# The shared expert's blocks in another order, its last steps between and behind the second wave's, and the final norms of the first three blocks block by block

## The chip, the cores and the metric

The kernel runs on one core of a Trainium2 chip. The metric is the device time of one execution in microseconds (us). Five engines work side by side, each through its own list of instructions in a fixed order: PE (TensorE, matmuls and transposes into PSUM), DVE (VectorE), ACT (ScalarE), POOL (GpSimd, which here also issues the indirect DMAs) and SP (SyncE, which issues most other DMAs). They wait for each other by semaphores only.

## What is computed

One post-norm transformer layer on 2048 tokens of width 128: causal attention with 16 heads, a layer norm, then a mixture of eight experts of which each token takes one, with one shared expert that all tokens take, and a second layer norm.

```python
x = layernorm(x + attention(x))            # 2048 tokens, D = 128
logits = x @ router_w.T                    # 8 experts
top_idx, score = argmax(logits), sigmoid(max(logits))
xs = x * score
h = silu(xs @ gate[e]) * (xs @ up[e])      # FF = 256, e = top_idx of the token
moe_out = h @ down[e]
sh = silu(x @ shared_gate) * (x @ shared_up) @ shared_down
out = layernorm(x + moe_out + sh)
```

## The kernel before

The tokens are 4 blocks of 512, each 4 tiles of 128. All engines walk through one list, `plan`, and each picks out of it what is its own, so one position in the list sets the order on every engine. The first 500 us are attention and are the same in both kernels. The list behind it is `moe`, built in L286 to L327.

The experts work in two waves: wave 0 is blocks 0 to 2 (19 sorted tiles, k = 0 to 18), wave 1 is block 3 (11 sorted tiles, k = 19 to 29). For a wave, `route` scores the tokens (PE L1352, then a chain of DVE instructions L1039 to L1060 that ends with the scaled tokens `xs`, which SP stores at L655). POOL sums the one-hot rows (`hot_before`, L789). `positions` (PE L1382 to L1385, DVE L1095 to L1122) finds each token's slot, `order` (PE L1393, DVE L1128) turns that into the list of tokens of each sorted tile. Then, tile by tile: `gather` (POOL L803, indirect DMA), `sorted_in` (PE L1401, a transpose, and its copy, in wave 0 on DVE L1134, in wave 1 on ACT L917), `gate_up` (PE L1410, ACT L929, DVE L1146 and L1148), `hid_turn` (PE L1419, ACT L936), `expert_out` (PE L1427, its copy on DVE L1141 in wave 0 and on ACT L923 in wave 1, and the store by SP at L662). The steps of several tiles are staggered: `gate_up` of a tile stands three tiles ahead of its `hid_turn`.

When all tiles of a wave are stored, `return` brings the rows back to the order of the tokens: four indirect DMAs of POOL (L816) for each block. The first `return` of a wave (blocks 0 and 3) waits until the wave's last store has landed, and all of POOL's later work, `hot_before` for block 3 among it, waits behind it.

The shared expert has for each block two steps `shared` (b, f), one for each half of its 256 hidden columns (PE L1362, four records of 512 columns; ACT L910; DVE L1067 and L1071), and one `shared_out` b (PE L1370, 16 records; DVE L1078 adds into `x_sb`). I call the PE work of either one unit. A `shared` takes two PSUM banks, (0, 1) or (2, 3), and the same four banks serve `gate_up`. These steps are the `filler`: `fill(n)` puts n of them between others, by the table `FILL`.

The second norm of block b is `add2`, `stats2`, `aggr2` (DVE L1156, L951, L957 and L959), `rstd2` (POOL, a power, L824), `norm2` (DVE L962, and a store of 256 KB by SP at L666). Block 3 does it tile by tile: `last_moments` (DVE L1173, L951, L957, L959, then POOL L828), `last_norm` (DVE L962, store of 64 KB at L671).

Before the change, the list from the route of block 3 on reads: `expert_out` 18, `route` 3, `shared` (0,0), (0,1), (1,0), `shared_out` 0, `shared` (1,1), `return` 1, `positions` 1, `shared` (2,0), `shared_out` 1, `shared` (2,1), `order` 1, `shared` (3,0), `shared_out` 2, `shared` (3,1), wave 1 with `shared_out` 3, `return` 2 and the moments of blocks 0 to 2 in between, one `rstd2` for all twelve tiles, `return` 3, `norm2` 0, 1, 2, and the four last tiles.

Of the kernel before, what the change touches and what calls it, by code (L numbers as in the profile page):

```python
# [11 lines left out]
ALU = mybir.AluOpType  # L12
# [3 lines left out]
P = 128  # L16
# [26 lines left out]
GATHER_AHEAD = 4  # L43
FILL = (1, 3, 5, 3, 1)

SHARED_OUT_AT = 11
RETURN_AT = 11
MOMENTS_AT = 9

# [172 lines left out]
def block_kernel(nc, x, Wq, bq, Wk, bk, Wv, bv, Wo, bo, router_w, w_gate, w_up, w_down,  # L222
# [62 lines left out]
    moe = []  # L285

    shared = [("shared", n // 2, n % 2) for n in range(2 * NB)]
    for b in range(NB):
        shared.insert(3 * b + 3, ("shared_out", b))
    mine = [it for it in shared if it[0:2] == ("shared", NB - 1)]  # L290
    before_mine = shared.index(mine[0])
    filler = first_wave + [[it] for it in shared[:before_mine]]
# [7 lines left out]
    for t in range(T0, NT + 3):  # L300
# [12 lines left out]
    moe.append(("order", 1))  # L313
    fill(len(filler) - 1)

    between = [(SHARED_OUT_AT, filler.pop()[0]), (RETURN_AT, ("return", 2))] + [
        (MOMENTS_AT + (3 * b + n) // 2, (kind, b)) for b in range(NB - 1) for n, kind in enumerate(("add2", "stats2", "aggr2"))]
# [9 lines left out]
    plan = plan + moe  # L327


# [45 lines left out]
    with ctx:  # L375
# [218 lines left out]
        def _(sp):  # L594
# [43 lines left out]
            for it in plan:  # L638
# [18 lines left out]
                elif it[0] == "expert_out":  # L657
                    k = it[1]
                    kept, n = of_wave(expert_out_kept, k)
                    sp.wait_ge(kept, n + 1)  # L660
                    row = (k - sorted_tiles[wave_of(k)][0]) * P
                    sp.dma_start(sorted_dram[wave_of(k)][row:row + P, :], x_out[:, k % 4, :]).then_inc(expert_out_stored[k % 4], 16)  # L662
                elif it[0] == "norm2":
                    b = it[1]
                    sp.wait_ge(y_ready, b + 1)
# [10 lines left out]
        def _(pool):  # L676
# [43 lines left out]
            for it in plan:  # L720
# [112 lines left out]
        def _(act):  # L833
# [13 lines left out]
            for it in plan:  # L847
# [56 lines left out]
                elif kind == "shared":  # L904
                    _, b, f = it
                    r = b * FC + f
                    act.wait_ge(shared_made, r + 1)
# [32 lines left out]
        def _(dve):  # L940
# [25 lines left out]
            for it in plan:  # L966
# [95 lines left out]
                elif kind == "shared":  # L1062
                    _, b, f = it
                    r = b * FC + f
                    dve.wait_ge(shared_tanh, r + 1)
# [7 lines left out]
                elif kind == "shared_out":  # L1073

                    b = it[1]
                    dve.wait_ge(shared_out_made, b + 1)
                    so_far = x_sb[:, TPB * b:TPB * b + TPB, :].rearrange("p t d -> p (t d)")
# [72 lines left out]
                elif kind == "add2":  # L1150
                    b = it[1]
                    mine = slice(TPB * b, TPB * (b + 1))
                    for t in range(TPB * b, TPB * (b + 1)):
                        dve.wait_ge(returned[t], 16)
                    dve.wait_ge(shared_added, b + 1)
                    link(dve.tensor_tensor(x_sb[:, mine, :], x_sb[:, mine, :], yg[:, mine, :], ALU.add))  # L1156
# [5 lines left out]
                elif kind == "norm2":  # L1162
                    b = it[1]
                    dve.wait_ge(rstd2_ready, 1)
                    for t in range(TPB * b, TPB * b + TPB):
                        last = normalised(moments2[:, t, :], rstd2[:, t:t + 1], y_out[:, t, :], x_sb[:, t, :])
                    last.then_inc(y_ready, 1)
                elif kind == "last_moments":

                    T0 = it[1]  # L1170
                    dve.wait_ge(returned[T0], 16)
                    dve.wait_ge(shared_added, NB)
                    link(dve.tensor_tensor(x_sb[:, T0, :], x_sb[:, T0, :], yg[:, T0, :], ALU.add))  # L1173
# [9 lines left out]
        def _(pe):  # L1183
# [9 lines left out]
            def wait_bank(it):  # L1193

                for last in held_before[it]:
# [5 lines left out]
                            "scores": scores_read, "gate_up": expert_hid_ready, "shared": shared_ready}[last[0]]  # L1201
                    count = {"shared": FC * last[1] + last[-1], "q_in": 2 * last[1], "k_in": 2 * last[1] + 1}.get(last[0], last[1])
                    if last[0] in ("sorted_in", "expert_out"):
# [9 lines left out]
            for it in plan:  # L1213
# [141 lines left out]
                elif kind == "shared":  # L1355
                    _, b, f = it
                    r = b * FC + f
                    wait_bank(it)
# [5 lines left out]
                elif kind == "shared_out":  # L1364
                    b = it[1]
                    wait_bank(it)
                    pe.wait_ge(shared_ready, FC * (b + 1))
                    for t in range(TPB):
                        for f in range(FC):
                            last = mm(bank(it)[:, t * P:(t + 1) * P], hid[:, (FC * b + f) % 4, t * P:(t + 1) * P],  # L1370
                                      wd[:, E, f, :], start=f == 0, stop=f == FC - 1)
# [86 lines left out]
```

## Time and profile before

| what | value |
|---|---|
| median of 3 runs | 598.13 us (597.97 to 601.04) |
| the profiled execution | 595.15 us |
| its span, first to last instruction | 593.4 us |
| PE, DVE, ACT, POOL busy | 89%, 77%, 62%, 24% of the span |
| attention ends, PE's last work on the experts ends | 497 us, 577.5 us |

The profile is of one execution, which is 2.98 us below the median of the runs. Times below are counted from the start of its span. An engine's busy share is an average over stages; the change lies wholly behind 526 us, so only that stretch is read closely.

### The profile page before, as it was taken

How to read it: one execution, taken by the hardware profiler on the slowest of the kernel's cores; microseconds unless marked ns; L12 is line 12 of the kernel's file. 1: busy time of each engine (PE TensorE's matmuls, PEld its weight loads, DVE VectorE, ACT ScalarE, POOL GpSimd, SP SyncE). 2: the span in 40 equal slices, each digit the busy share in tenths (PEclk: the TensorE clock that was granted, in tenths of full speed). 3: DMA queues.
4: the chain of work that ended last, by engine and by line, in shares of the span. 5: the costliest groups of instructions: out<-in, count | busy, mean ns of one | idle time of the engine just before them, and what ended most of it. 6: DMA issues, size and time to landing. Idle time of an engine off the chain costs nothing.

```text
span 593.4 us, 14002 instructions
## 1 busy us (share of the span) xinstructions
PE 529.2 (89%) x5257; PEld 218.2 (37%) x5257; DVE 454.6 (77%) x765; ACT 365.1 (62%) x805; POOL 143.2 (24%) x268
## 2 busy tenths in 40 slices
PE   5487899899798999989999999999998999998880
PEld 3243333333333333333333333333324225654460
DVE  4777999899876789888888879879854425777673
ACT  3035676467477666778787877777787984331450
POOL 4633311211201111010101002002013156224744
PEclk9669999899989999999999999999999999999995
DMA  6341002501000420001001000000001012211233
GB/s 152 106 111 54 2 3 58 143 17 31 1 28 2 121 68 2 30 1 29 2 1 29 2 9 21 2 3 2 1 2 36 24 33 56 44 57 34 48 66 93
DMA packets 28882, 22.60 MB, mean 38 GB/s; under 512 B 3528, under 2 KB 28048, under 8 KB 28816
## 3 DMA queue, kind: packets, MB, share of 16 engines
q1 hardware_dynamic: 26848, 18.43, 11.0%
q0 software_dynamic: 1536, 3.15, 3.1%
q8 instruction: 43, 0.70, 0.5%
q14 instruction: 23, 0.19, 0.1%
q10 hardware_dynamic: 432, 0.13, 0.1%
HBM read 8.00 MB, written 4.06 MB: 20 GB/s over the span
## 4 chain that ended last, share of the span: by engine, by line
PE 64%; DVE 12%; issue 6%; ACT 5%; POOL 5%; SPq 4%; DMA 2%; POOLq 0%; DVEq 0%; ACTq 0%
PE out_ps L1319 22%; PE ring_ps L1299 18%; PE score_ps L1263 10%; DVE part_max L1001 6%; SPq L620 3%; ACT probs L876 3%; PE score_ps L1410 3%; POOL probs L736 2%; PE ring_ps L1330 2%; PE ring_ps L1427 1%; PE score_ps L1299 1%; PE score_ps L1270 1%; POOL k_stack L816 1%; PE score_ps L1362 1%; ACT oT L890 1%
## 5 line engine op out<-in xcount | busy, mean ns | idle before, releaser
L1001 DVE TENSOR_REDUCE part_max<-score_ps 128x2 f32<-128x1024 f32 (+3 forms) x320 | 326.1, 1060 | 46.3 <-PE score_ps L1263 27.8
L876 ACT ACTIVATE probs<-ring_ps 128x512 f32<-128x512 f32 (+3 forms) x608 | 289.9, 531 | 113.8 <-PE ring_ps L1299 112.3
L1299 PE MATMUL ring_ps<-q_stack,k_stack 64*128 64x512 bf16 (+3 forms) x1216 | 179.1, 350 | 8.7 <-ACT probs L876 5.5
L1319 PE MATMUL out_ps<-probs,v_aug 128*32 128x256 f32 (+3 forms) x2144 | 174.1, 396 | 11.8 <-POOL probs L736 9.8
L1263 PE MATMUL score_ps<-k_stack,q_stack 64*128 64x512 bf16 (+3 forms) x640 | 119.8, 361 | 13.1 <-DVE part_max L1001 6.6
L1299 PEld LDWEIGHTS ring_ps<-q_stack,k_stack 64*128 64x128 bf16 x1216 | 54.0, 94 | 74.8 <-ACT probs L876 44.1
L736 POOL TENSOR_SCALAR_AFFINE_SELECT probs<-probs 128x512 f32<-128x512 f32 x64 | 40.7, 637 | 161.8 <-ACT probs L876 161.7
L1319 PEld LDWEIGHTS out_ps<-probs,v_aug 128*32 128x32 f32 x2144 | 43.0, 108 | 99.1 <-ACT probs L876 42.0
L1263 PEld LDWEIGHTS score_ps<-k_stack,q_stack 64*128 64x128 bf16 x640 | 34.0, 94 | 88.6 <-issue 41.3
L747 POOL CAST max_parts<-row_max 128x16 bf16<-128x16 f32 x48 | 9.6, 200 | 124.4 <-DVE row_max L1009 122.4
L803 POOL DMA_INDIRECT qk_parts<-xs_dram,q_stack x30 | 30.7, 1024 | 25.5 <-DVE q_stack L1128 17.7
L1270 PE MATMUL score_ps<-mask_wide,ident_wide 64*128 64x64 bf16 (+1 forms) x512 | 36.1, 215 | 0.0
L1410 PE MATMUL score_ps<-w_gu,qk_parts 128*128 x60 | 31.8, 613 | 0.0
L1270 PEld LDWEIGHTS score_ps<-mask_wide,ident_wide 64*128 64x128 bf16 x512 | 27.1, 100 | 10.7 <-issue 2.0
L757 POOL TENSOR_TENSOR rstd<-rstd,minus_half 128x1 f32<-128x1 f32 x16 | 8.9, 556 | 89.1 <-DVE rstd L959 89.1
L929 ACT ACTIVATE qk_parts<-score_ps 128x256 f32<-128x256 f32 x30 | 11.5, 384 | 28.5 <-PE score_ps L1410 27.9
L1146 DVE SCALAR_TENSOR_TENSOR qk_parts<-qk_parts,score_ps 128x256 f32<-128x256 f32 x30 | 12.6, 419 | 15.1 <-ACT qk_parts L929 14.9
L883 ACT ACTIVATE max_rows<-ring_ps 12x512 bf16<-12x512 f32 x15 | 8.7, 579 | 21.3 <-PE ring_ps L1278 21.2
L816 POOL DMA_INDIRECT k_stack<-sorted_dram,q_stack x16 | 16.8, 1049 | 15.4 <-DMA sorted_dram<-q_stack 10.7
L1427 PE MATMUL ring_ps<-wd,q_stack 128*128 x120 | 19.3, 284 | 0.2
L876 ACT ACTIVATE probs<-score_ps 128x512 f32<-128x512 f32 (+3 forms) x32 | 16.3, 544 | 1.6 <-PE ring_ps L1299 1.1
L1427 PEld LDWEIGHTS ring_ps<-wd,q_stack 128*128 128x128 f32 x120 | 15.7, 191 | 1.5 <-issue 0.8
(180 smaller groups left out, 403.6 us busy)
## 6 DMA issues: line engine op xcount, KB each, us to landing
q_stack<-qk_parts SPq DMA_DIRECT2D x36, 128.0 KB, 2.4
k_stack<-qk_parts SPq DMA_DIRECT2D x36, 128.0 KB, 2.4
sorted_dram<-q_stack SPq DMA_DIRECT2D x30, 64.0 KB, 1.5
x_sb<-in_L_attn_x_dram SPq DMA_DIRECT2D x4, 256.0 KB, 5.1
w_gu<-n_L_ffn_expert_gate_dram SPq DMA_DIRECT2D x8, 128.0 KB, 2.1
w_gu<-in_L_ffn_expert_up_dram SPq DMA_DIRECT2D x8, 128.0 KB, 2.2
wd<-n_L_ffn_expert_down_dram SPq DMA_DIRECT2D x8, 128.0 KB, 2.3
xs_dram<-qk_f SPq DMA_DIRECT2D x4, 256.0 KB, 2.3
```

Of the source, the lines that this page charges most:

```text
L620: sp.dma_start(to[p:P:HD, at, MAIN, :, :], parts).then_inc((q_stacked, k_stacked)[side][b], 16)
L736: pool.affine_select(out=square, in_=square, compare_op=ALU.is_ge, fill=0.0, base=0, pattern=[[0, 4], [1, P]], channel_multiplier=-1).then ...
L803: pool.indirect_dma_start(out=xg[:, k % 8, :], out_offset=None, in_=xs_dram[0:P * tiles[w][1], :], in_offset=bass.IndirectOffsetOnAxis(ap= ...
L816: pool.indirect_dma_start(out=yg[:, t, :], out_offset=None, in_=sorted_dram[w][:, :], in_offset=bass.IndirectOffsetOnAxis(ap=slot_i[:, t:t ...
L876: act.activation(probs[:, u % RING, 0:w], bank(("probs", u))[:, 0:w], ACT.Exp, scale=SCALE).then_inc(probs_ready, 1)
L1001: dve.tensor_reduce(out=part_max[:, s % 2, t, 2 * hp:2 * hp + 2, c], in_=score_ps[:, m % 2, :, 0:w], axis=AX.X, op=ALU.max).then_inc(score ...
L1263: last = mm(score_ps[:, m % 2, x, 0:w], q_stack[half, B % 2, MAIN, hh, t * P:(t + 1) * P], k_stack[half, c, MAIN, hh, 0:w], start=True, st ...
L1270: last = mm(score_ps[:, m % 2, x, w - P + skip:w], ident_wide[half, 64 + at:64 + at + P], mask_wide[half, at + skip:at + P], start=False, ...
L1299: last = mm(bank(unit)[:, 0:w], k_stack[half, j // TPB, rows, hh, keys], q_stack[half, B % 2, rows, hh, skip:BLK], start=rows == MAIN, sto ...
L1319: last = mm(out_ps[at:at + 32, lo:hi], v_aug[:, j, h * VC:h * VC + 32], probs[:, (4 * k + i) % RING, lo - skip:hi - skip], start=j == 0 an ...
L1410: mm(bank(it), xgT[:, k % 4, :], w_gu[:, bass.ds(e, 1), :].rearrange("p a n -> p (a n)"), start=True, stop=True).then_inc(gate_up_made, 1)
L1427: last = mm(bank(it)[:, 0:D], x_hidT[:, k % 2, f * P:(f + 1) * P], wd[:, bass.ds(e, 1), f, :].rearrange("p a n -> p (a n)"), start=f == 0, ...
```

## The change

Four things are changed in the list; what each instruction does stays the same.

- The shared expert's blocks go in the order 1, 2, 3, 0 (`SHARED`), each as `shared`, `shared`, `shared_out`. Three of its steps are put between the experts of wave 1 (`SHARED_AT`: `shared_out` 3 behind step 5, `shared` (0,0) behind step 7, `shared` (0,1) behind step 9), and `shared_out` 0 stands behind the last `expert_out`.
- `FILL` is (1, 2, 3, 3, 1) in place of (1, 3, 5, 3, 1).
- The moments of blocks 1 and 2 lie between the experts, later than before (`MOMENTS_AT`), each has a `rstd2` of its own, and their `norm2` stand between the last experts (`NORMS_AT`).
- Block 0's `add2`, `stats2`, `aggr2` and `rstd2` stand behind `return` 3, its `norm2` between the last tiles.

The waits count in the new order: `SHARED.index(b)` and `NORMED.index(b)` stand where b stood.

```diff
-FILL = (1, 3, 5, 3, 1)
-SHARED_OUT_AT = 11
+FILL = (1, 2, 3, 3, 1)
+SHARED = (1, 2, 3, 0)
+SHARED_AT = (5, 7, 9)
 RETURN_AT = 11
-MOMENTS_AT = 9
+MOMENTS_AT = (10, 13)
+NORMS_AT = 16
...
-    shared = [("shared", n // 2, n % 2) for n in range(2 * NB)]
-    for b in range(NB):
-        shared.insert(3 * b + 3, ("shared_out", b))
...
+    shared = [it for b in SHARED for it in [("shared", b, f) for f in range(FC)] + [("shared_out", b)]]
+    before_mine = shared.index(("shared", NB - 1, 0))
...
-    fill(len(filler) - 1)
...
+    fill(len(filler) - 1 - len(SHARED_AT))
...
+    between = [(at, filler.pop(0)[0]) for at in SHARED_AT] + [(RETURN_AT, ("return", 2))]
+    between += [(MOMENTS_AT[b - 1] + n // 2, (kind, b)) for b in (1, 2) for n, kind in enumerate(("add2", "stats2", "aggr2"))]
+    between += [(NORMS_AT, ("rstd2", b)) for b in (1, 2)] + [(NORMS_AT + b, ("norm2", b)) for b in (1, 2)]
...
-    moe += [("rstd2",), ("return", NB - 1)] + [("norm2", b) for b in range(NB - 1)]
+    moe += [filler.pop(0)[0], ("return", NB - 1), ("add2", 0), ("stats2", 0), ("aggr2", 0), ("rstd2", 0)]
...
         moe.append(("last_moments", T0))
+        if T0 == NT - TPB + 1:
+            moe.append(("norm2", 0))
...
                 elif kind == "rstd2":
-                    n = NT - TPB
-                    pool.wait_ge(var2_ready, NB - 1)
-                    pool.tensor_tensor(rstd2[:, 0:n], rstd2[:, 0:n], minus_half[:, 0:n], ALU.pow).then_inc(rstd2_ready, 1)
+                    b = it[1]
+                    mine = slice(TPB * b, TPB * (b + 1))
+                    pool.wait_ge(var2_ready, NORMED.index(b) + 1)
+                    pool.tensor_tensor(rstd2[:, mine], rstd2[:, mine], minus_half[:, 0:TPB], ALU.pow).then_inc(rstd2_ready, 1)
```

In the changed file lines L1039 to L1173 of DVE stand 7 lines lower, L1352 of PE 7, L1370 to L1427 8, those of POOL and SP 6 (L824 and L828 7).

PE, behind the last tiles of wave 0, before (`rT` is the route, `w_gu` with `xT` or `qk_f` is a `shared` step, `wd,k_stack` a `shared_out`, `hot` the positions, `q_stack` alone the order):

```order
L1352 MATMUL ring_ps<-rT,qk_f 128x8 x4
L1362 MATMUL score_ps<-xT,w_gu 128x512 x6
L1370 MATMUL ring_ps<-wd,k_stack 128x128 x8
L1362 MATMUL score_ps<-xT,w_gu 128x512 x2
L1382 MATMUL ring_ps<-hot,q_stack 128x32
L1383 MATMUL ring_ps<-hot_before,q_stack 128x32
L1385 MATMUL ring_ps<-hot_before,q_stack 128x8
L1362 MATMUL score_ps<-qk_f,w_gu 128x512 x2
L1370 MATMUL ring_ps<-wd,k_stack 128x128 x8
L1362 MATMUL score_ps<-qk_f,w_gu 128x512 x2
L1393 MATMUL ring_ps<-q_stack 128x11 x4
```

and of the change:

```order
L1359 MATMUL ring_ps<-rT,qk_f 128x8 x4
L1435 ISA
L1435 MATMUL ring_ps<-wd,q_stack 128x128
L1435 ISA
L1435 MATMUL ring_ps<-wd,q_stack 128x128
L1369 MATMUL score_ps<-xT,w_gu 128x512 x4
L1390 MATMUL ring_ps<-hot,q_stack 128x32
L1391 MATMUL ring_ps<-hot_before,q_stack 128x32
L1393 MATMUL ring_ps<-hot_before,q_stack 128x8
L1378 MATMUL ring_ps<-wd,k_stack 128x128 x8
L1369 MATMUL score_ps<-qk_f,w_gu 128x512 x4
L1401 MATMUL ring_ps<-q_stack 128x11 x4
```

The route now stands ahead of `expert_out` 18, and two units instead of five stand between the route and the positions.

DVE, the same place, before (`q_stack<-ring_ps` is the copy of an `expert_out`, L1039 to L1060 the route):

```order
L1141 TENSOR_SCALAR q_stack<-ring_ps 128x128 x4
L1039 COPY logits<-ring_ps 128x32
L1043 TENSOR_REDUCE top<-logits 128x4
L1047 TENSOR_TENSOR logits<-logits,top 128x32
L1050 TENSOR_TENSOR logits<-logits,order 128x32
L1052 TENSOR_REDUCE best<-logits 128x4
L1053 TENSOR_TENSOR hot<-logits,best 128x32
L1058 TENSOR_SCALAR score<-score 128x4
L1060 TENSOR_SCALAR qk_f<-x_sb,score 128x128 x4
L1067 SCALAR_TENSOR_TENSOR k_stack<-k_stack,score_ps 128x512
```

and of the change:

```order
L1148 TENSOR_SCALAR q_stack<-ring_ps 128x128 x3
L1046 COPY logits<-ring_ps 128x32
L1050 TENSOR_REDUCE top<-logits 128x4
L1054 TENSOR_TENSOR logits<-logits,top 128x32
L1057 TENSOR_TENSOR logits<-logits,order 128x32
L1059 TENSOR_REDUCE best<-logits 128x4
L1060 TENSOR_TENSOR hot<-logits,best 128x32
L1065 TENSOR_SCALAR score<-score 128x4
L1067 TENSOR_SCALAR qk_f<-x_sb,score 128x128 x4
L1148 TENSOR_SCALAR q_stack<-ring_ps 128x128
L1074 SCALAR_TENSOR_TENSOR k_stack<-k_stack,score_ps 128x512
```

The copy of `expert_out` 18, the last of wave 0, now stands behind the whole route.

POOL, from the first `return` to the end, before (`k_stack<-sorted_dram` is a `return`, `qk_parts<-xs_dram` the gathers, `minus_half` the powers):

```order
L816 DMA k_stack<-sorted_dram,q_stack 128x128 x4
L789 TENSOR_TENSOR hot_before<-hot_before,hot 128x8 x4
L816 DMA k_stack<-sorted_dram,q_stack 128x128 x4
L803 DMA qk_parts<-xs_dram,q_stack 128x128 x11
L816 DMA k_stack<-sorted_dram,q_stack 128x128 x4
L824 TENSOR_TENSOR k_stack<-k_stack,minus_half 128x12
L816 DMA k_stack<-sorted_dram,q_stack 128x128 x4
L828 TENSOR_TENSOR k_stack<-k_stack,minus_half 128x1 x4
```

and of the change:

```order
L822 DMA k_stack<-sorted_dram,q_stack 128x128 x4
L795 TENSOR_TENSOR hot_before<-hot_before,hot 128x8 x4
L822 DMA k_stack<-sorted_dram,q_stack 128x128 x4
L809 DMA qk_parts<-xs_dram,q_stack 128x128 x11
L822 DMA k_stack<-sorted_dram,q_stack 128x128 x4
L831 TENSOR_TENSOR k_stack<-k_stack,minus_half 128x4 x2
L822 DMA k_stack<-sorted_dram,q_stack 128x128 x4
L831 TENSOR_TENSOR k_stack<-k_stack,minus_half 128x4
L835 TENSOR_TENSOR k_stack<-k_stack,minus_half 128x1 x4
```

One power of four columns now stands between the last `return` and the powers of the last four tiles; in the list of SP the 256 KB stores of blocks 1 and 2 now stand between the stores of the last sorted tiles, that of block 2 ahead of the last one's.

## Rows read from the trace of the kernel before

**Rows 1.** Windows: stretch, its us; busy us (x instructions) by engine; clock, DMA, GB/s.

```profile
560.00:570.00 10.00, 10.00 (x62) 7.32 (x61) 8.03 (x30) 5.45 (x20) 7.37 (x7) 1.00 0.51 75
```

**Rows 2.** Timeline of POOL: start us, us, line, operation, [idle before, releaser].

```profile
531.43 1.12 POOL L816 DMA_INDIRECT k_stack<-sorted_dram,q_stack  x1 [6.71 <-DMA sorted_dram<-q_stack]
...
536.51 1.06 POOL L789 TENSOR_TENSOR hot_before<-hot_before,hot 128x8 bf16<-128x8 bf16 x4
```

**Rows 3.** Timeline of DVE, route, positions and order of wave 1.

```profile
528.64 0.29 DVE L1141 TENSOR_SCALAR q_stack<-ring_ps 128x128 f32<-128x128 f32 x1 [0.35 <-PE ring_ps L1427]
...
530.93 0.87 DVE L1060 TENSOR_SCALAR qk_f<-x_sb,score 128x128 f32<-128x128 f32 x4
...
540.89 0.16 DVE L1095 COPY q_stack<-ring_ps 128x8 f32<-128x8 f32 x1
...
547.74 0.69 DVE L1071 TENSOR_TENSOR k_stack<-k_stack,score_ps 128x512 f32<-128x512 f32 x1
548.34 0.16 DVE L1128 CAST q_stack<-ring_ps 128x11 int32<-128x11 f32 x1
```

**Rows 4.** Timeline of PE, units of the shared expert and wave 1's first transpose.

```profile
529.25 3.68 PE L1362 MATMUL score_ps<-xT,w_gu 128*128 128x512 f32 x8
...
535.17 2.01 PE L1370 MATMUL ring_ps<-wd,k_stack 128*128 128x128 f32 x16
...
548.57 2.02 PE L1370 MATMUL ring_ps<-wd,k_stack 128*128 128x128 f32 x16
...
552.39 0.30 PE L1401 MATMUL ring_ps<-ident,qk_parts 128*128 128x128 f32 x1
```

**Rows 5.** Timeline of PE, its longest idle time, near the start.

```profile
22.46 0.29 PE L1263 MATMUL score_ps<-k_stack,q_stack 64*128 64x128 bf16 x2 [5.92 <-DMA k_stack<-qk_parts]
```

**Rows 6.** Windows around that idle time (columns as in rows 1).

```profile
20.00:21.00 1.00, 0.00 (x0) 0.00 (x0) 1.00 (x5) 0.00 (x0) 0.62 (x1) 0.60 0.82 209
...
24.00:36.00 12.00, 8.28 (x82) 3.77 (x78) 11.17 (x15) 0.59 (x1) 7.57 (x21) 0.50 0.01 2
36.00:40.00 4.00, 3.65 (x31) 1.99 (x33) 1.91 (x5) 2.17 (x4) 1.16 (x6) 0.50 0.67 177
40.00:41.00 1.00, 1.00 (x12) 0.61 (x9) 0.68 (x2) 0.87 (x2) 0.52 (x1) 0.66 0.71 206
```

**Rows 7.** Timeline of PE, wave 1: transposes of two tiles, the last outputs.

```profile
567.91 0.27 PE L1401 MATMUL ring_ps<-ident,qk_parts 128*128 128x128 f32 x1
...
569.54 0.27 PE L1401 MATMUL ring_ps<-ident,qk_parts 128*128 128x128 f32 x1
...
576.00 1.49 PE L1427 MATMUL ring_ps<-wd,q_stack 128*128 x8
```

**Rows 8.** Timeline of DVE, the second norm.

```profile
571.00 0.69 DVE L1156 TENSOR_TENSOR x_sb<-x_sb,k_stack 128x512 f32<-128x512 f32 x1 [1.64 <-DMA k_stack<-sorted_dram,q_stack]
...
576.44 3.17 DVE L962 TENSOR_SCALAR k_stack<-x_sb,k_stack 128x128 f32<-128x128 f32 x12 [0.87 <-POOL k_stack L824]
583.29 0.29 DVE L1173 TENSOR_TENSOR x_sb<-x_sb,k_stack 128x128 f32<-128x128 f32 x1 [3.69 <-DMA k_stack<-sorted_dram,q_stack]
...
589.21 0.35 DVE L962 TENSOR_SCALAR k_stack<-x_sb,k_stack 128x128 f32<-128x128 f32 x1 [0.44 <-POOL k_stack L828]
```

**Rows 9.** Timeline of ACT, its last instruction.

```profile
577.53 0.28 ACT L923 ACTIVATE q_stack<-ring_ps 128x128 f32<-128x128 f32 x1 [0.51 <-PE ring_ps L1427]
```

**Rows 10.** Timeline of SP, the stores of blocks 0 to 2.

```profile
578.30 1.71 SPq L666 DMA_DIRECT2D out_dram<-k_stack  x3
```

**Rows 11.** DMA issues behind 500 us: KB each, median us to landing.

```profile
out_dram<-k_stack SPq DMA_DIRECT2D x3, 256.0 KB, 2.8
```

**Rows 12.** Timeline of POOL, powers and the last block's return.

```profile
574.09 2.31 POOL L824 TENSOR_TENSOR k_stack<-k_stack,minus_half 128x12 f32<-128x12 f32 x1 [4.89 <-DVE k_stack L959]
580.37 1.07 POOL L816 DMA_INDIRECT k_stack<-sorted_dram,q_stack  x1 [3.97 <-DMA sorted_dram<-q_stack]
...
585.42 1.10 POOL L828 TENSOR_TENSOR k_stack<-k_stack,minus_half 128x1 f32<-128x1 f32 x2
```

More of the change, by code:

```diff
@@ L313, in block_kernel @@
     moe.append(("order", 1))
-    fill(len(filler) - 1)
-    between = [(SHARED_OUT_AT, filler.pop()[0]), (RETURN_AT, ("return", 2))] + [
-        (MOMENTS_AT + (3 * b + n) // 2, (kind, b)) for b in range(NB - 1) for n, kind in enumerate(("add2", "stats2", "aggr2"))]
+    fill(len(filler) - 1 - len(SHARED_AT))
+    between = [(at, filler.pop(0)[0]) for at in SHARED_AT] + [(RETURN_AT, ("return", 2))]
+    between += [(MOMENTS_AT[b - 1] + n // 2, (kind, b)) for b in (1, 2) for n, kind in enumerate(("add2", "stats2", "aggr2"))]
+    between += [(NORMS_AT, ("rstd2", b)) for b in (1, 2)] + [(NORMS_AT + b, ("norm2", b)) for b in (1, 2)]
     for n, step in enumerate(experts(1)):
@@ L320, in block_kernel @@
         moe += [it for at, it in between if at == n]
-    moe += [("rstd2",), ("return", NB - 1)] + [("norm2", b) for b in range(NB - 1)]
+    moe += [filler.pop(0)[0], ("return", NB - 1), ("add2", 0), ("stats2", 0), ("aggr2", 0), ("rstd2", 0)]
+    assert not filler
     for T0 in range(NT - TPB, NT):
         moe.append(("last_moments", T0))
+        if T0 == NT - TPB + 1:
+            moe.append(("norm2", 0))
         if T0 > NT - TPB:
@@ L327, in block_kernel @@
     plan = plan + moe
+    NORMED = [it[1] for it in plan if it[0] == "norm2"]
     ring_kinds = ("q_in", "k_in", "x_in", "v_in", "maxrows", "heads_turn", "out_turn", "out_proj",
@@ L664, in _ @@
                     b = it[1]
-                    sp.wait_ge(y_ready, b + 1)
+                    sp.wait_ge(y_ready, NORMED.index(b) + 1)
                     sp.dma_start(out_tiles[:, TPB * b:TPB * b + TPB, :],
@@ L905, in _ @@
                     _, b, f = it
-                    r = b * FC + f
+                    r = FC * SHARED.index(b) + f
                     act.wait_ge(shared_made, r + 1)
@@ L1063, in _ @@
                     _, b, f = it
-                    r = b * FC + f
+                    r = FC * SHARED.index(b) + f
                     dve.wait_ge(shared_tanh, r + 1)
@@ L1075, in _ @@
                     b = it[1]
-                    dve.wait_ge(shared_out_made, b + 1)
+                    dve.wait_ge(shared_out_made, SHARED.index(b) + 1)
                     so_far = x_sb[:, TPB * b:TPB * b + TPB, :].rearrange("p t d -> p (t d)")
@@ L1163, in _ @@
                     b = it[1]
-                    dve.wait_ge(rstd2_ready, 1)
+                    dve.wait_ge(rstd2_ready, NORMED.index(b) + 1)
                     for t in range(TPB * b, TPB * b + TPB):
@@ L1201, in wait_bank @@
                             "scores": scores_read, "gate_up": expert_hid_ready, "shared": shared_ready}[last[0]]
-                    count = {"shared": FC * last[1] + last[-1], "q_in": 2 * last[1], "k_in": 2 * last[1] + 1}.get(last[0], last[1])
+                    count = {"shared": FC * SHARED.index(last[1] % NB) + last[-1], "shared_out": SHARED.index(last[1] % NB), "q_in": 2 * last[1], "k_in": 2 * last[1] + 1}.get(last[0], last[1])
                     if last[0] in ("sorted_in", "expert_out"):
@@ L1356, in _ @@
                     _, b, f = it
-                    r = b * FC + f
+                    r = FC * SHARED.index(b) + f
                     wait_bank(it)
@@ L1366, in _ @@
                     wait_bank(it)
-                    pe.wait_ge(shared_ready, FC * (b + 1))
+                    n = SHARED.index(b)
+                    pe.wait_ge(shared_ready, FC * (n + 1))
                     for t in range(TPB):
                         for f in range(FC):
-                            last = mm(bank(it)[:, t * P:(t + 1) * P], hid[:, (FC * b + f) % 4, t * P:(t + 1) * P],
+                            last = mm(bank(it)[:, t * P:(t + 1) * P], hid[:, (FC * n + f) % 4, t * P:(t + 1) * P],
                                       wd[:, E, f, :], start=f == 0, stop=f == FC - 1)
```

6 lines of the change are left out of this document (2 added, 4 removed).

## The prediction

> **What bounds the kernel now.** I read first the windows by stage: the change touches nothing ahead of 526 us, so everything hangs on the last 67 us. There the windows show one stretch in which PE never rests, 560 to 570 us, in the second wave's experts [rows 1]. On either side of it the chain of waits changes hands. So I went through the timelines of PE, DVE and POOL and wrote down three hand-over points that any version must pass.
>
> The first is the token list of wave 1, DVE's L1128 at 548.34 [rows 3]; I call its start D. No gather of wave 1 can be issued before it. It comes 7.45 us after the first instruction of the positions (540.89), and DVE has no pause in between: the position chain, then two `shared` steps and one `shared_out`. The second is the copy of the last sorted tile, which ends at 577.81 [rows 9], D + 29.47. The third is POOL's return of block 3, which starts at 580.37, and from which the last norm (589.21) is 8.84 us away [rows 8, 12]. Behind that lie a store and the end of the program, which the change leaves alone.
>
> **When the token list comes.** The diff invites the reading that the positions come earlier, since two units of PE instead of five stand ahead of them. PE is not what they would then wait for. They need POOL's sums of the one-hot rows, and those stand behind `return` 0 on POOL: it begins at 531.43, having waited for the store of the last tile of wave 0, and the sums end at 536.51 + 1.06 = 537.57, 6.14 us later [rows 2]. That alone makes 537.6 the earliest time. The change then moves this chain back. The copy of tile 18 stood ahead of the route on DVE, at 528.64; it now stands behind the route's whole chain, whose last four instructions end at 531.80 [rows 3]. The route itself can start some 0.65 us earlier, because half of the last outputs' 1.34 us of matmuls on PE (judged from the alike 1.49 us at the end, [rows 7]) moves behind it. So the copy starts at about 531.15, 2.5 us late. SP has the store of `xs` ahead of it too: about 0.4 us of issue, and up to 0.9 more if the 64 KB land behind its 256 KB. `return` 0 starts at 534.3 to 535.2, the sums are ready at 540.4 to 541.3; I take 540.9. By coincidence this is when DVE reached the positions anyway (540.89). The advance of the positions is worth nothing: 0.
>
> **The hole this leaves on PE.** Two `shared` steps take 3.68 us [rows 4]. PE has them done at about 529.1 + 3.7 = 532.8 and then stands until 540.9: 8.1 us idle, where before it was busy with three more units. It costs twice. The work comes later: `shared_out` 1 and both steps of block 2 now follow one another behind the positions, 3 x 1.84 = 5.5 us, and with ACT's and DVE's part of the last step (ACT about 0.6 for the same 512 columns for which DVE needs 0.69, and DVE twice 0.69 [rows 3]) the list would be read at 540.9 + 5.5 + 2.0 = 548.4. That is still level with 548.34. But the clock will not hold. After 5.92 us of idleness [rows 5] the granted clock fell to half (1.2 of 2.4 GHz) within the window from 20 to 21, and it stayed at 0.50 for the 12 us from 24 to 36, in which PE was busy 8.28 us with gaps; only from 36 on, with PE busy 3.65 of 4 us, did it climb, at 40 to 41 [rows 6]. I expect the same here: half clock when PE starts again at 540.9, full clock after 4.3 us of unbroken work (busy from 36.35 on; a mean of 0.66 in the window 40 to 41 puts the step at 40.68). The first 4.3 us then do the work of 2.15, so the three units end 2.15 us later and D moves to about 550.6: **+2.3 us**. Bounds: 0 if the clock holds, +5.6 if it comes back only after D (5.5 more for the three units, on half clock throughout).
>
> The Trainium skill, page "TensorE: Matmul & The Clock Gate", section "Why this matters for your kernels", advises against pauses of PE between bursts of matmuls, since after one the clock goes back to half. That rule speaks against this change; by it this term stands, without it the term is 0 and the sum 2.3 us less. The 5.92 us pause of this trace agrees with it.
>
> **From the list to the last tile.** Before, behind D PE had 4.05 us to the first transpose of wave 1 (552.39), with `shared_out` 2 from 548.57 on [rows 3, 4]. Of the change stand there `shared_out` 2 and both steps of block 3: 0.2 + 3 x 1.84 = D + 5.8. Then come two transposes and one `gate_up`, and `shared_out` 3, which needs DVE's end of block 3: it ends near D + 9.8. From there PE has the rest: 11 tiles of 1.64 us each (569.54 - 567.91 [rows 7]) less the 1.1 us done, 17.0; two `shared` steps of block 0, 3.7; 0.2 for slower last outputs. That is D + 30.7, and I add 1.0 for waits: about 0.5 because `shared` (0,0) needs the banks of tiles 19 and 20, which DVE must have read, and 0.5 because DVE carries the moments of blocks 1 and 2 together with the last tiles. With the copy, 0.3, the last tile is copied at D + 32.0, against D + 29.5: **+2.6 us**. What softens it is counted in: PE's idle time in the gather-bound start of the wave before, and DVE's 1.64 us wait for `return` 2 at 571.00 [rows 8], which the later `add2` no longer has. Bounds: +1.0 with none of the waits and a quicker start, +3.6 with twice the waits.
>
> **The last store and SP's queue.** Before, the three 256 KB stores were issued behind the last tile's (578.30, [rows 10]) and hurt nobody. Now that of block 2 stands ahead of it. DVE can give block 2's norms only after tile 29's hidden values, two times four instructions of 3.17 / 12 = 0.26 us [rows 8]: some 0.3 us after ACT's last copy. Add SP's issue of 1.71 / 3 = 0.57 at most [rows 10], and the last tile's store goes out 0.75 us late. It may also wait on the wires for the two large stores, which land in 2.8 us each [rows 11]; nothing in the trace has this pair in this order. Bounds 0.2 and 1.75 us; I take **+1.0 us**, near the part that is sure.
>
> **The last tiles.** Before, POOL's first powers of the last tiles came right behind the fourth indirect DMA: 585.42, with 0.55 us each [rows 12]. Block 0's power of four columns now stands between. Twelve columns took 2.31, one 0.55, so four are about 0.55 + 3 x 0.16 = 1.03 us. `last_norm` of the first tile was waiting for POOL already, so all of it shows: +1.03. In the same place DVE has the four norms of block 0, 1.06 us, while POOL makes the powers of tiles 12 and 13, 1.1 us; these two overlap, but then DVE goes on with two tiles' moments and four norms back to back, and ends at 10.4 instead of 8.84 behind POOL's start: **+1.55 us**. Bounds: +0.5 if the short power costs 0.55 and DVE overlaps better, +2.1 if both are in line. Block 0's sums themselves (shared output, addition, statistics) are hidden: DVE has 4 us of idle time while the return lands (3.69 before 583.29 [rows 8]). The norms of blocks 0 to 2 that leave their old place (3.17 us, [rows 8]) give back nothing, since they lay in that same idle time.
>
> **The sum.** 2.3 + 2.6 + 1.0 + 1.55 = 7.45 us. Against the profiled execution 595.15 + 7.45 = 602.6; against the median of the runs, which stands 2.98 us higher for reasons outside this stretch, 598.13 + 7.45 = **605.6 us**, 1.2% slower. A change of 0.5% (3.0 us) is about what a measurement of this kernel can tell from none.
>
> **The rivals.**
>
> The clock holds, or is back before it counts: D does not move, the rest stands. 598.13 + 5.15 = 603.3. For it: PE had many pauses of up to 1 us in the last 60 us at clock 1.00. Against it: none was near 8 us, and the one of 5.92 was enough. 0.20.
>
> The half clock lasts beyond the list, as it did for 20 us at the start: D + 5.6, and the rest on top, 598.13 + 5.6 + 5.15 = 608.9. For it: the chain from 548 on has another pause of PE, until DVE has finished block 2. Against it: from 540.9 on PE has three units without a gap. 0.10.
>
> The second wave swallows the extra units and the store is not late: the terms are 2.3, 0, 0 and 0.5, so 600.9; with the clock kept, 598.6. This is the case in which nothing can be told. It needs PE's idle time behind D to be larger than I count. 0.12.
>
> Faster than before: the positions do come early. That turns on one thing, the time at which POOL's sums end; below about 538.5 the change wins. If tile 18's copy slipped by nothing and the pause of PE stayed below 5 us, the positions would start at 537.7, DVE would reach the list at 537.9 + 5.5 + 2.0 = 545.4, 2.9 us ahead, and with the 1.64 us wait at `return` 2 gone and the last tiles as before the time would be 598.13 - 2.9 - 1.64 = 593.6. Against it: DVE's order is fixed, and the copy stands behind the route. 0.05.
>
> **How the numbers follow.** Forecast 0.53, clock holds 0.20, nothing to tell 0.12, half clock lasts 0.10, faster 0.05. The range goes from 600.5, which cuts off the faster case and the lower half of the one with nothing to tell, to 609.5, above the case of the long half clock and the forecast with its upper bounds for store and wave (605.6 + 0.75 + 1.0, rounded up for a spread of some us between executions, as 597.97 to 601.04). Faster by over 0.5%: 0.05. Within 0.5%: 0.12. Slower by over 0.5%: 0.83.
>
> **What would show it.** In the profile of the change: `return` 0 on POOL starts near 534.5 instead of 531.43, and the copy of tile 18 on DVE near 531.2. PE has a pause of about 8 us before the positions, with the granted clock at 0.50 in the windows behind it. The list is read near 550.6. The last copy on ACT is 32 us behind it. The gap from that copy to POOL's last `return` is 3.6 us, before 2.56. The last norm stands 10.4 us behind POOL's start. Any of these at its old value takes its term out of the sum. I would be wrong altogether if the sums on POOL ended before 538.5, or if PE's pause behind the route were not there.

## The result

The changed kernel took 607.25 us (median of 5 runs, 604.73 to 608.53), the kernel before, on the same chip, 597.97 (595.18 to 601.04). The ratio is 1.015, with a 95% interval of 1.0114 to 1.0187: slower by 9 us. The profiled executions stand at 595.15 and 604.73 us, with spans of 593.4 and 603.0.

All line numbers of the changed kernel are 6 to 8 higher, as said above. Where a new line is named below, the old one stands in brackets.

The list of tokens (D) and the positions on DVE, with the copy of the last tile of wave 0 ahead of them, answer to [rows 3]. Timeline of DVE, changed kernel: start us, us, line, operation, [idle before, releaser].

```profile
531.73 0.28 DVE L1148 TENSOR_SCALAR q_stack<-ring_ps 128x128 f32<-128x128 f32 x1
...
541.77 0.17 DVE L1102 COPY q_stack<-ring_ps 128x8 f32<-128x8 f32 x1 [6.31 <-PE ring_ps L1393]
...
551.16 0.16 DVE L1135 CAST q_stack<-ring_ps 128x11 int32<-128x11 f32 x1
...
598.76 0.34 DVE L969 TENSOR_SCALAR k_stack<-x_sb,k_stack 128x128 f32<-128x128 f32 x1 [0.44 <-POOL k_stack L835]
```

The copy (L1148 [L1141]) is 3.1 us later than before, and DVE then stands 6.31 us for the positions. Timeline of POOL, answering to [rows 2, 12]:

```profile
535.31 1.06 POOL L822 DMA_INDIRECT k_stack<-sorted_dram,q_stack  x1 [9.94 <-DMA sorted_dram<-q_stack]
...
540.37 1.04 POOL L795 TENSOR_TENSOR hot_before<-hot_before,hot 128x8 bf16<-128x8 bf16 x4
...
588.44 1.08 POOL L822 DMA_INDIRECT k_stack<-sorted_dram,q_stack  x1 [5.35 <-DMA sorted_dram<-q_stack]
...
593.48 1.05 POOL L831 TENSOR_TENSOR k_stack<-k_stack,minus_half 128x4 f32<-128x4 f32 x1
594.51 1.21 POOL L835 TENSOR_TENSOR k_stack<-k_stack,minus_half 128x1 f32<-128x1 f32 x2
```

The first return starts at 535.31 in place of 531.43, the sums end at 541.41, and 0.1 us later PE has the positions. Timeline of PE, answering to [rows 4]:

```profile
541.51 0.18 PE L1390 MATMUL ring_ps<-hot,q_stack 128*128 128x32 bf16 x1 [8.12 <-issue]
...
541.64 3.76 PE L1378 MATMUL ring_ps<-wd,k_stack 128*128 128x128 f32 x16
545.19 3.98 PE L1369 MATMUL score_ps<-qk_f,w_gu 128*128 128x512 f32 x8
549.00 0.25 PE L1401 MATMUL ring_ps<-q_stack 128*128 128x11 f16 x4
551.39 2.50 PE L1378 MATMUL ring_ps<-wd,k_stack 128*128 128x128 f32 x16 [2.14 <-DVE k_stack L1078]
553.67 4.85 PE L1369 MATMUL score_ps<-qk_f,w_gu 128*128 128x512 f32 x8
```

There are two pauses, of 8.12 and of 2.14 us. A `shared_out` behind the first takes 3.76 us where it took 2.01 before; the two `shared` steps behind the second take 4.85 where 3.60 to 3.68 is usual. The windows show why (the third column from the right is the granted clock):

```profile
535.00:536.00 1.00, 0.00 (x0) 0.00 (x0) 0.47 (x1) 0.00 (x0) 0.69 (x1) 0.85 0.00 0
...
545.00:546.00 1.00, 1.00 (x4) 0.53 (x3) 0.93 (x5) 0.00 (x0) 0.91 (x1) 0.53 0.28 66
546.00:547.00 1.00, 1.00 (x4) 0.52 (x3) 0.85 (x2) 0.00 (x0) 0.79 (x1) 1.00 0.24 66
...
552.00:553.00 1.00, 1.00 (x10) 1.00 (x9) 0.00 (x0) 0.00 (x0) 0.91 (x1) 0.88 0.00 0
553.00:556.00 3.00, 3.00 (x8) 1.69 (x7) 0.69 (x1) 0.00 (x0) 2.12 (x3) 0.50 0.23 46
556.00:557.00 1.00, 1.00 (x3) 0.38 (x2) 0.00 (x0) 0.15 (x1) 0.96 (x1) 0.91 0.26 61
```

The clock went from 2.4 to 1.2 GHz at about 535.7 and back at 545.9, and then, which I had not forecast, down again at 552.8 and up at 556.2, while PE was busy.

The end of the wave on ACT answers to [rows 9]:

```profile
584.74 0.28 ACT L930 ACTIVATE q_stack<-ring_ps 128x128 f32<-128x128 f32 x1 [0.41 <-PE ring_ps L1435]
```

To compare executions I count from the transposes of x of block 3 on PE (525.48 before, 526.13 in the change), since what lies ahead is the same program; call that point X. Of each stage this is the length in us, for both kernels, the forecast and the eight experiments below (e1 is the first, and so on). I call the second stage, from the list to the end of the last copy, the wave.

| stage | before | forecast | changed | e1 | e2 | e3 | e4 | e5 | e6 | e7 | e8 |
|---|---|---|---|---|---|---|---|---|---|---|---|
| X to the list, D | 22.86 | 25.2 | 25.03 | 23.26 | 23.28 | 22.22 | 18.58 | 22.86 | 17.07 | 22.86 | 25.15 |
| D to the end of the last copy | 29.47 | 32.1 | 33.86 | 33.68 | 32.11 | 33.89 | 33.85 | 29.37 | 32.15 | 28.31 | 32.17 |
| to the start of POOL's last `return` | 2.56 | 3.56 | 3.42 | 4.14 | 4.15 | 4.74 | 3.42 | 2.45 | 2.50 | 3.40 | 2.46 |
| to the last norm | 8.84 | 10.4 | 10.32 | 10.41 | 10.41 | 10.34 | 10.51 | 8.90 | 8.87 | 10.37 | 10.86 |
| to the end | 4.19 | 4.19 | 4.24 | 4.21 | 4.17 | 4.22 | 4.17 | 4.18 | 4.17 | 4.16 | 4.23 |
| sum | 67.9 | 75.4 | 76.9 | 75.7 | 74.1 | 75.4 | 70.5 | 67.8 | 64.8 | 69.1 | 74.9 |

Each column is one profiled execution. Where programs agree in a stage, the first two rows repeat closely: 22.86 three times, 25.03 and 25.15, and the wave at 33.68 to 33.89 in four profiles. The third row does not: from 3.40 to 4.74 with the same order of stores.

### The profile page after: what moved, and what is told of

It is laid out like the page before. It is cut to its first block, busy times and chain, and to the rows that moved or that the text cites. A ratio compares the mean times of both kernels' runs of the same rounds, so it can differ in the third digit from the quotient of the medians.

```text
span 603.0 us, 14003 instructions
## 1 busy us (share of the span) xinstructions
PE 532.5 (88%) x5257; PEld 221.2 (37%) x5257; DVE 454.7 (75%) x765; ACT 364.7 (60%) x805; POOL 143.2 (24%) x270
## 4 chain that ended last, share of the span: by engine, by line
PE 68%; DVE 12%; issue 6%; ACT 5%; POOL 3%; SPq 3%; DMA 2%; POOLq 0%; DVEq 0%; ACTq 0%
PE out_ps L1326 22%; PE ring_ps L1306 18%; PE score_ps L1270 9%; DVE part_max L1008 6%; ACT probs L883 3%; PE score_ps L1418 3%; PE score_ps L1369 3%; SPq L626 2%; POOL probs L742 2%; PE ring_ps L1337 2%; PE score_ps L1306 1%; PE ring_ps L1378 1%; PE ring_ps L1237 1%; PE score_ps L1277 1%; PE ring_ps L1435 1%
## 5 line engine op out<-in xcount | busy, mean ns | idle before, releaser
L917 ACT ACTIVATE k_stack<-score_ps 128x512 f32<-128x512 f32 x8 | 4.8, 597 | 28.9 <-PE score_ps L1369 28.9
```

## The experiments

The ratios below are to the kernel before on the same chip. The lines of a kernel into which lines were added are a few higher than those of the change.

### Work in PE's pauses

The added matmuls write into a PSUM bank that nobody reads any more, and nobody waits for them.

```diff
                 elif kind == "positions":
...
+                    if w == 1:
+                        for _ in range(8):
+                            mm(out_ps[:, :], w_gu[:, E, 0:P], x1T[1], start=True, stop=True)
                     wait_bank(it)
                     pe.wait_ge(hot_summed, hi)
```

> The changed kernel, with eight matmuls of 512 columns (7.4 us of PE's work, into a bank that nobody reads any more) in PE's first pause, ahead of the positions. Only PE's activity in the pause is changed, nobody waits for them. Theory (the pause lets the clock fall, and the three units behind it then take 7.5 us instead of 5.5): clock 1.00 up to 549 us, PE's start of the positions unchanged near 541.5, the token list read 1.9 us earlier than in the changed kernel (near 549.2), the whole 1.9 us shorter, more if the second fall of the clock at 552.9 goes too (1.4 us). Rival (the list is set by ACT and DVE behind the last unit, the clock does not matter): the same time as the change.

1.0162 (1.0111 to 1.0214), 604.58 us against 595.69. The profile, PE and then DVE:

```profile
541.38 0.18 PE L1393 MATMUL ring_ps<-hot,q_stack 128*128 128x32 bf16 x1 [1.25 <-issue]
...
549.49 3.60 PE L1378 MATMUL ring_ps<-wd,k_stack 128*128 128x128 f32 x16 [2.45 <-DVE k_stack L1078]
```

```profile
549.26 0.16 DVE L1135 CAST q_stack<-ring_ps 128x11 int32<-128x11 f32 x1
```

The positions come as in the change (15.38 us behind X in both), the clock stays full up to 549, and D lies 23.26 us behind X: 1.77 less than in the change. So the first fall costs 1.8 us, and the rival, that the clock does not matter for the list, is refuted. But the clock now falls in the second pause (2.45 us), at 549.4, and the wave is about as long as in the change (33.68). The sum is 1.2 us less than the change's, because the last `return` came 0.7 us later; the whole time doesn't resolve that.

The second kernel puts two such matmuls into the second pause too:

```diff
                 elif kind == "shared_out":
                     b = it[1]
+                    if b == 2:
+                        for _ in range(2):
+                            mm(out_ps[:, :], w_gu[:, E, 0:P], x1T[1], start=True, stop=True)
                     wait_bank(it)
```

> As e1_first_hole, and two more such matmuls (1.8 us) in PE's second pause, ahead of shared_out 2, where the changed kernel's clock fell a second time (0.50 from 552.9 to 556.1). Theory: clock 1.00 in the whole second half, last copy on ACT 3.4 us earlier against the changed kernel, whole time 3.4 us shorter, so about 1.0095 of the kernel before. Rival (the second fall is hidden, since the wave behind is bound by the gathers): as e1_first_hole.

1.0102 (1.0062 to 1.0143), 602.69 us. Windows over both former pauses:

```profile
533.00:543.00 10.00, 8.91 (x21) 3.61 (x19) 3.41 (x8) 1.19 (x2) 4.88 (x8) 1.00 0.20 59
549.00:560.00 11.00, 9.53 (x41) 5.26 (x41) 6.19 (x12) 2.31 (x6) 6.18 (x7) 1.00 0.15 37
```

The clock is 1.00 throughout, and the wave is 1.75 us shorter than in the change and 1.57 shorter than in e1 (32.11). Both falls together cost 3.5 us up to the last copy; the sum is 2.8 less, again because the last `return` came 0.7 us later. What stays of the wave's lengthening is 32.11 - 29.47 = 2.64. It is a net figure: PE has three units more behind D (5.5 us), which fill idle time, and the moved norms shorten the wave by themselves (1.16 us, e7 below). No run takes the units apart from it. That the second fall would be hidden is refuted.

### The last copy of wave 0 ahead of the route again

```diff
-FILL = (1, 2, 3, 3, 1)
+FILL = (1, 3, 2, 3, 1)
```

> The changed kernel with the table FILL = (1, 3, 2, 3, 1): expert_out 18 and its copy stand ahead of the route again, everything else as in the change. Theory: the copy on DVE starts near 529.3 instead of 531.73 and has no large store ahead of it on SP, so return 0 starts near 532.2 instead of 535.31, the sums end 3.1 us earlier (538.3), PE's pause shrinks from 8.1 to about 5 us, and all that follows comes 3.1 us earlier if the clock still falls, 5 us earlier if it does not: 1.006 to 1.010 of the kernel before. Rival (the pause is PE's own, and nothing waits for the sums): the same time as the change.

1.0112 (1.0072 to 1.0153). Timeline of POOL, then of PE:

```profile
534.65 1.06 POOL L822 DMA_INDIRECT k_stack<-sorted_dram,q_stack  x1 [7.42 <-DMA sorted_dram<-q_stack]
```

```profile
540.85 0.19 PE L1390 MATMUL ring_ps<-hot,q_stack 128*128 128x32 bf16 x1 [5.41 <-issue]
```

X is 527.99 here, so the return starts 6.66 behind it, 2.5 less than in the change (9.18), and the pause is 5.41 instead of 8.12. D is 22.22 behind X, 2.81 less. The clock fell all the same. The copy's place thus costs the return 2.5 us, as the prediction of the change had it (this experiment's own text said 3.1), and the list a little more. The profile gave 1.3 us of this back at a place that has nothing to do with it: SP's issue of a 256 KB store took 1.77 us in place of 0.41.

### POOL's sums ahead of its first return

```diff
-    moe += [("return", 0), ("x_turn", NB - 1)]
+    moe += [("x_turn", NB - 1)]
...
-    moe.append(("route", NB - 1))
+    moe += [("route", NB - 1), ("return", 0)]
```

> The changed kernel with return 0 behind the route of block 3 in the list, so that POOL makes the sums of block 3 ahead of its first return. Theory: sums ready near 532, positions on PE right behind the two shared steps (533.5), no pause there, clock 1.00, token list near 543 instead of 551.2. Then POOL's two returns are the next bound: they end near 545.6, first gather near 546.2 (552.1 in the change, 549.3 before), last copy on ACT near 575, and the span about 593, the same as before (0.995 to 1.003), since the tail keeps its 10.3 us behind the last return. Rival (the sums are not what the positions wait for): the positions stay at 541.5 and the time at that of the change.

1.0055 (1.0032 to 1.0078), 598.71 us. PE and DVE:

```profile
532.58 0.18 PE L1390 MATMUL ring_ps<-hot,q_stack 128*128 128x32 bf16 x1
...
534.96 3.45 PE L1378 MATMUL ring_ps<-wd,k_stack 128*128 128x128 f32 x16 [2.17 <-DVE k_stack L1078]
...
544.27 2.62 PE L1378 MATMUL ring_ps<-wd,k_stack 128*128 128x128 f32 x16 [2.14 <-DVE k_stack L1078]
```

```profile
544.05 0.16 DVE L1135 CAST q_stack<-ring_ps 128x11 int32<-128x11 f32 x1
```

That is the cause of the late list, shown by one moved item: with the sums early the positions run at once, D is 18.58 behind X in place of 25.03, and 6.3 us of the sum are gone. The expected time was a little better (0.995 to 1.003), with the list near 543 where it came at 544.05 and the last copy near 575 where it ended at 577.90. The likely reason stands in the rows: the change puts each `shared_out` right behind its block's two `shared` steps; PE then waits for DVE 2.17 and 2.14 us, and the clock fell behind both pauses. The wave (33.85) is as long as in the change, so the rest of the slowdown stays.

The same move in the kernel before:

> The kernel before (not the change) with return 0 behind the route of block 3 in the list, nothing else. Theory: POOL's sums are early, but before the change nobody waited for them, since five units of the shared expert stood ahead of the positions on PE; so the token list is read when it was, some 22.9 us behind the transposes of x, and the time is that of the kernel before (0.998 to 1.003). Rival (POOL's returns bound the kernel before as well): faster by some us.

0.9985 (0.9954 to 1.0015). D at 22.86 behind X and a sum of 67.8: nothing. Before the change nobody waited for the sums. They became a bound only because the change brings PE to the positions earlier and makes the sums later.

Both together, with the old order of the shared steps:

```diff
-FILL = (1, 3, 5, 3, 1)
+FILL = (1, 3, 2, 3, 1)
```

> The kernel before with return 0 behind the route and FILL = (1, 3, 2, 3, 1): the positions stand behind two units, the order behind three more, and the shared steps keep their old order, in which each shared_out stands behind the next block's first step, so that PE has work while DVE makes the hidden values. Theory: no pause of PE over 1 us, clock 1.00, token list 17.5 us behind the transposes of x (22.9 before, 25.0 in the change), first gather near 545.5 (after POOL's eight returns), first transpose of wave 1 near 550 with all gathers ahead of it, PE without a gap to the end of the wave, last copy on ACT some 4 to 5 us earlier than before: 0.991 to 0.994 of the kernel before. Rival (the wave's end is set by what follows the list at a fixed distance of 29.5 us): 5 us earlier still; or (PE's work is what counts and it was full before): no gain.

0.9957 (0.993 to 0.9984), 594.15 us against 596.89: faster than both kernels, than the one before by 0.4%. Windows from the route to the end of the wave, of this kernel and of the kernel before:

```profile
531.00:555.00 24.00, 21.49 (x96) 12.22 (x95) 17.82 (x51) 4.51 (x9) 16.42 (x19) 1.00 0.21 56
555.00:577.00 22.00, 20.85 (x114) 13.95 (x113) 18.50 (x62) 12.83 (x45) 10.46 (x9) 1.00 0.27 53
```

```profile
529.00:552.00 23.00, 20.76 (x91) 11.43 (x90) 17.28 (x50) 4.39 (x8) 11.17 (x15) 1.00 0.17 44
552.00:577.00 25.00, 22.28 (x114) 14.08 (x114) 17.48 (x58) 13.17 (x44) 15.86 (x14) 1.00 0.32 59
```

D comes 17.07 behind X (forecast 17.5), 5.8 earlier than before, yet the sum gains 3.2 and not the 4 to 5 that I expected. The first transpose of wave 1, expected near 550, came at 554.68: PE is as far behind X there as before (26.8 and 26.9 us), as it still has the same 11 units to do and small waits for DVE among them. The gain lies behind it. The kernel before waits there for gathers, three times, 0.94 us the longest, and this one does not:

```profile
553.63 0.30 PE L1401 MATMUL ring_ps<-ident,qk_parts 128*128 128x128 f32 x1 [0.94 <-DMA qk_parts<-xs_dram,q_stack]
```

From the first transpose to `shared_out` 3 PE takes 10.44 us in place of 12.10, and from there to the start of its last outputs 10.25 in place of 11.51; in that second part `return` 2 is early too, and DVE's wait of 1.64 us for it [rows 8] is gone. PE is idle 1.15 of 22 us, before 2.72 of 25. Both rivals were wrong: the wave's end doesn't follow the list at a fixed distance, and PE was not full before.

### The norms alone, and the stores alone

In the kernel before, only the parts of the change that concern the norms (the edit is cut to its main lines):

```diff
-MOMENTS_AT = 9
+MOMENTS_AT = (10, 13)
+NORMS_AT = 16
...
+    between += [(MOMENTS_AT[b - 1] + n // 2, (kind, b)) for b in (1, 2) for n, kind in enumerate(("add2", "stats2", "aggr2"))]
+    between += [(NORMS_AT, ("rstd2", b)) for b in (1, 2)] + [(NORMS_AT + b, ("norm2", b)) for b in (1, 2)]
...
-    moe += [("rstd2",), ("return", NB - 1)] + [("norm2", b) for b in range(NB - 1)]
+    moe += [("return", NB - 1), ("add2", 0), ("stats2", 0), ("aggr2", 0), ("rstd2", 0)]
```

> The kernel before with only the norms of the change: a power for each block, the moments of blocks 1 and 2 later, their norms and stores between the last experts, block 0's moments, power and norm behind the last return and between the last tiles. The shared expert stays in its old order. Theory: the list and PE as before; from the last copy on ACT to POOL's last return 0.9 to 2 us more than 2.56, from there to the last norm 10.3 us instead of 8.84, so 2.3 to 3.5 us slower, 1.004 to 1.006, less what the later add2 gives back on DVE ahead of the last tiles (up to 1.6 us). Rival (the norms between the experts are hidden): the same time.

1.0025 (0.9999 to 1.0051), less than a time can tell; the profile tells it. From the last copy to the return 3.40 (before 2.56), to the last norm 10.37 (8.84), together 2.4 us lost as expected, and 1.16 us won in the wave (28.31), where DVE stands 0.52 us for `return` 2 instead of 1.64 [rows 8]. Sum +1.2. So the rival, that the norms between the experts are hidden, is wrong for the end and right for the wave.

And in the changed kernel, the two 256 KB stores behind the last tile's on SP:

```diff
-                elif it[0] == "norm2":
+                elif it[0] == "norm2" and it[1] or it[0] == "return" and it[1] == NB - 1:
+                    for b in NORMED[0:2] if it[0] == "return" else ():
+                        sp.wait_ge(y_ready, NORMED.index(b) + 1)
+                        sp.dma_start(out_tiles[:, TPB * b:TPB * b + TPB, :],
+                                     y_out[:, TPB * b:TPB * b + TPB, :]).then_inc(y_stored, 16)
+                elif it[0] == "norm2":
```

> The changed kernel with the 256 KB stores of blocks 1 and 2 issued by SP behind the store of the last sorted tile, as before the change; the norms themselves stay where the change puts them. Theory: from the last copy on ACT to POOL's last return 2.6 us again instead of 3.42, and the whole 0.9 us shorter than the change. Rival (DVE's norms or POOL delay the last return, not the stores): 3.4 us stay.

1.0167 (1.0114 to 1.0221). The whole time doesn't show it, the profile does. Chain of waits, the last tile's store, of the change and of this kernel:

```profile
584.85 0.41 SPq L672
585.31 2.23 DMA sorted_dram<-q_stack
```

```profile
585.28 1.52 DMA sorted_dram<-q_stack
```

Copy to return is 2.46 instead of 3.42, the 0.9 us. It is split otherwise than I had it: in the change SP issued the store only 0.3 us late, and the store took 0.7 us longer to land behind the large ones. The landing took 2.09 to 2.23 us in all six profiles with a large store ahead of it, and 1.52 to 1.63 in the four without. Half of the gain went again in the same profile, where POOL's first indirect DMA took 1.53 us instead of 1.08 (10.86 to the last norm). Why is not shown: in the kernel before, too, it ran close behind the large stores, and took 1.07.

This profile holds an answer that wasn't asked for. It has the same pause of 2.14 us ahead of `shared_out` 2, but the clock stays full behind it:

```profile
553.31 2.02 PE L1383 MATMUL ring_ps<-wd,k_stack 128*128 128x128 f32 x16 [2.14 <-DVE k_stack L1083]
```

```profile
553.00:557.00 4.00, 3.69 (x21) 2.77 (x22) 0.93 (x3) 0.00 (x0) 2.38 (x3) 1.00 0.10 18
```

and its wave takes 32.17 us, as with the filled pauses. The stores, which this kernel moves, lie 30 us further on. So the 1.7 us can come and go with the execution: this order of steps with the pause left empty had the second fall in four profiles (the change, e1, e3, e4) and not in this one. It also means that e2 shows what the fall costs, but not that the filled pause is what prevented it.

## Why the forecast held, point by point

The forecast was 605.6 us, 7.45 more than before; measured were 607.25 and, by ratio, 9.0 us more; the profiles differ by 8.95 us behind X (and 0.65 ahead of it, where both programs are the same).

**When the list comes.** The argument that the positions would win nothing, because POOL's sums stand behind `return` 0, was right and is the core of it: e4 undoes that alone and D comes 6.45 us earlier. The copy of tile 18 was put 2.5 us later; measured 3.1 (528.64 to 531.73), 2.44 of it against X. That the route would start 0.65 us earlier holds too (its first instruction on DVE stands 4.02 us behind X before, 3.39 in the change). The return starts 3.2 us later against X, in my bounds of 2.9 to 3.8. Pause of PE: 8.1 forecast, 8.12 found. D: +2.3 forecast, +2.17 found. Part of that closeness is luck: with the clock kept full the list was level in the forecast and is 0.40 late in e1, and the fall was to cost 2.15 and cost 1.77; the two errors cancel.

**The clock.** Down within the pause, up 4.4 us after PE started again (541.5 to 545.9); forecast 4.3. In e3 and e8 it was 3.9 and 4.7, so the 0.1 us of agreement is chance. The Trainium skill, page "TensorE: Matmul & The Clock Gate", section "Why this matters for your kernels", advises against pauses of PE between bursts of matmuls. For the pause of 8.12 us this trace agrees (granted clock 0.50 behind it). The step that was missing is the second fall. I had the second pause in view, in the rival of the long half clock, but priced it only there. It was worth 1.6 to 1.75 us (e2 against e1 and against the change; e8 against the change 1.69).

The trace of the kernel before could have warned of it, since the 5.92 us pause is not its only one. After a pause of 3.00 us in the attention PE was busy again from 162.69, and the clock fell 0.9 us later, at about 163.6, and stayed down for 3.4 us:

```profile
162.69 0.64 PE L1319 MATMUL out_ps<-probs,v_aug 128*32 128x256 f32 x8 [3.00 <-POOL probs L736]
```

```profile
163.00:164.00 1.00, 1.00 (x14) 0.35 (x7) 0.00 (x0) 0.00 (x0) 0.22 (x1) 0.78 0.00 0
164.00:166.00 2.00, 2.00 (x16) 0.42 (x12) 1.23 (x1) 1.71 (x4) 0.00 (x0) 0.50 0.00 0
```

That is the form of the change's second fall, which came 1.4 us after PE had started again (551.39, 552.8) and also lasted 3.4 us.

**From the list to the last tile.** +2.6 forecast, +4.39 found. The difference is the second fall; without it the term is +2.64 (e2) or +2.70 (e8). The prediction's own parts add up to D + 32.0, that is 2.5 and not 2.6. In e8, where the clock stayed full, `shared_out` 3 ends at D + 9.8, as forecast, and the last output at D + 31.9 (forecast 31.7 with the waits). Of the 1.0 us of waits the rows show the half for the banks (PE waits 0.46 us for DVE ahead of `shared` (0,0)); the other half is only in the sum. That the wave would swallow the extra units, a rival of the prediction, is refuted by the same +2.64.

**The last store.** +1.0 forecast, +0.86 found, confirmed by e7 (+0.84) and e8 (-0.96). The mechanism was right, its parts were not: 0.3 SP and 0.6 to 0.7 landing, where I had put 0.75 on SP. Block 2's norms were done at 584.83, 0.2 us ahead of ACT's last copy and not 0.3 behind it. The term isn't steady either: e1, e2 and e3, with the same stores, had +1.6, +1.6 and +2.2, through long issues on SP (last section).

**The last tiles.** +1.55 forecast, +1.48 found, +1.53 in e7. The power of four columns took 1.05 us, estimated at 1.03. The row that shows it (POOL L831 at 593.48, then L835) stands in the section on the result; DVE waits 1.06 us for it:

```profile
594.57 1.37 DVE L969 TENSOR_SCALAR k_stack<-x_sb,k_stack 128x128 f32<-128x128 f32 x5 [1.06 <-POOL k_stack L831]
```

So the sum of terms was 1.5 us short, practically all of it in one term, the wave, where the second fall was left out. Of the rivals, that of the kept clock is refuted by the windows; the long half clock had a part of the truth, since the clock fell twice; the early positions (faster) stood and fell with the point named for it, the end of POOL's sums: 541.41 here. With the sums early the list does come 6.45 us earlier than in the change (e4), but even then the kernel isn't faster than before (1.0055); e6, which also keeps the old order of the shared steps and the old norms, is.

## What to carry to other kernels

Before moving a step forward, look for the last of its inputs on every queue, not only for the work ahead of it on its own engine: here the matmuls ahead of the positions were taken away and the engine then stood 8 us for a sum of 1 us, queued behind an unrelated wait on another engine. Work taken out of such a place leaves a hole that costs twice, by the work that comes later and by the clock. And work that lies in idle time (the norms, the stores) is free only where it lies; put into the last chain it shows there (2.4 us in e7, of which the wave gave 1.16 back).

## What was not expected of the hardware

Pauses of PE between 2.1 and 2.5 us, in or behind which the clock fell to half, were met five times: once in the change, in e1 and in e3, and twice in e4. In e8 the same pause of 2.14 us stayed without a fall. In the last 67 us of the kernel before, pauses of up to 0.98 us had none. In its attention, though, the clock fell at about 109.0 with no pause longer than 1.10 us just ahead of it (PE was busy 0.14, 0.34 and 0.68 us in the three windows of 1 us from 106 to 109). PE's row, and the windows from 108 on:

```profile
106.86 0.39 PE L1263 MATMUL score_ps<-k_stack,q_stack 64*128 64x512 bf16 x2 [1.10 <-DVE part_max L1001]
```

```profile
108.00:109.00 1.00, 0.68 (x11) 0.32 (x11) 1.00 (x5) 0.00 (x0) 0.00 (x0) 0.97 0.69 191
109.00:112.00 3.00, 3.00 (x22) 1.31 (x20) 2.68 (x5) 0.45 (x2) 0.58 (x3) 0.50 0.65 179
```

So the length of the last pause alone doesn't settle it. The second stretch at half clock in the change (552.8 to 556.2) made two `shared` steps take 4.85 us instead of the 3.60 of e2 and e8.

SP's issue of a DMA took 0.39 to 0.55 us among the last stores of the wave, but 1.77 us once in e3 (the store of block 2) and 1.27 and 1.24 us once in e1 and e2 (the last but one tile's store). The last `return` started 1.3 us later in e3 and 0.7 later in e1 and e2, against the change's 3.42. The cause stays open.
